# A vision tower on one core: low parts of the probabilities made by VectorE, the last batch's order and the expert stage's sum

## The edit

VectorE makes the low part of tile 7 in batches 0 to 2 and of tiles 3 to 7 in the last batch, with a semaphore of its own (`plo_vector`); GpSimd makes the others. `low_of` says which semaphore, and which count, stands for a tile; the ring's wait is now for the tile two before by that function.

In the last batch the class rows go between two score tiles near its start, the maxima of the class rows come ahead of the class keys, the value projection of the class column goes before the last values of batch 2, and the order on VectorE is a new one.

In the expert stage, `class_sums` moves from the end of attention to beside the first step; the weights' transposition and their copy for batch 1 move into batch 1; for all batches but the last the sum is split by VectorE into f16 high and low (`esplit`, in the place of `eterm`) and folded by two f16 products instead of one f32 product; and the class token's sum moves from step 7 to step 6 of the last batch.

```diff
+        esplit = eterm.bitcast(F16).rearrange("p (g n) -> p g n", g=2)
+        fold16 = sb("fold16", [128, D], F16)
-        KEY_AT = (2, 2, 1, 1)
-        CLASS_AT = (4, 4, 3, 3)
+        KEY_AT = (2, 2, 1, 2)
+        CLASS_AT = (4, 4, 3, 4)
-        LAST_SIDE = {2: "class rows", 4: "class scores", 6: "first norms"}
+        LAST_SIDE = {4: "class scores", 6: "first norms"}
+        LOW_ON_VECTOR = {(0, 7), (1, 7), (2, 7), (3, 3), (3, 4), (3, 5), (3, 6), (3, 7)}
+        def low_of(b, t):
+            n = b * TILES + t + 1
+            by_vector = sum(divmod(k, TILES) in LOW_ON_VECTOR for k in range(n))
+            return (plo_vector, by_vector) if (b, t) in LOW_ON_VECTOR else (plo_done, n - by_vector)
...
# ScalarE, exponentials
-                    elif b == B - 1 and t == 0:
-                        values_hi(B - 1)
+                    elif b == B - 1 and t == 3:
+                        square(N2, 128, TILES)
-                    act.wait_ge(plo_done, b * TILES + t + 1)
+                    if b * TILES + t >= P_RING:
+                        act.wait_ge(*low_of(*divmod(b * TILES + t - P_RING, TILES)))
-                    if b == B - 1 and t == 2:
-                        square(N2, 128, TILES)
+                    if b == B - 2 and t == TILES - 1:
+                        values_hi(B - 1)
...
# VectorE
+            def low_part(b, t):
+                dve.wait_ge(exp_done, b * TILES + t + 1 + SCORE_RING)
+                dve.wait_ge(lo_used, b * TILES + t + 1)
+                nc.vector.tensor_tensor(Plo[:, t % PART_RING, :], P32[:, t % P_RING, :], Phi[:, t % PART_RING, :],
+                                        ALU.subtract).then_inc(plo_vector, 1)
...
                 split_class_key(b + 1)
+                low_parts(b, TILES - 1, TILES)
             values_low(3)
             normalise(B - 2)
             second_centre(0)
+            class_row_maxima()
             class_key_rows(B - 1)
-            class_row_maxima()
             norm_variance(N2, 128, TILES)
+            low_parts(B - 1, 3, 4)
             second_scale(0)
+            low_parts(B - 1, 4, 5)
             second_centre(1)
+            low_parts(B - 1, 5, 6)
...
+            low_parts(B - 1, 6, 7)
             norm_again(0)
+            low_parts(B - 1, 7, TILES)
             gate_ranks(0)
+            norm_variance(N2 + 1, 128, TILES)
+            normalise(B - 1)
...
-            normalise(B - 1)
             gate_weights(0)
-            norm_variance(N2 + 1, 128, TILES)
             second_scale(1)
+            def split_sum(b):
+                dve.wait_ge(sum_ready, (b + 1) * (PAIRS - 1))
+                nc.vector.tensor_copy(esplit[:, 0, :], esum).then_inc(sum_hi, 1)
+                dve.wait_ge(sum_hi, b + 1)
+                nc.vector.tensor_tensor(esplit[:, 1, :], esum, esplit[:, 0, :], ALU.subtract).then_inc(sum_lo, 1)
...
-                    elif u == 7:
-                        class_token()
+                        if u == 6 and b == B - 1:
+                            class_token()
                         term(b, u // 2 - 1)
+                    if u == 1 and b == B - 1:
+                        split_sum(b - 1)
                     beside(b, u)
+                    if u == 1 and 0 < b < B - 1:
+                        split_sum(b - 1)
...
# GpSimd
-            low_parts(B - 1, 0, 2)
+            low_parts(B - 1, 0, 3)
             rstd(N2, 128, TILES)
-            low_parts(B - 1, 2, TILES)
+            low_parts(B - 1, 3, TILES)
...
# TensorE
+                        elif b == B - 1:
+                            class_rows()
                         scores(b, 3)
...
-                elif b == B - 1:
-                    class_sums()
                 values_low(b, TILES - 1)
...
-                    nc.tensor.matmul(to, esum[:, 128 * i:128 * i + 128], fold[:, :], start=True, stop=False)
+                    if b < B - 1:
+                        for g in range(2):
+                            nc.tensor.matmul(to, esplit[:, g, 128 * i:128 * i + 128], fold16[:, :], start=(g == 0), stop=False)
+                    else:
+                        nc.tensor.matmul(to, esum[:, 128 * i:128 * i + 128], fold[:, :], start=True, stop=False)
...
-                if u == 1:
+                if u == 0:
+                    class_sums()
+                elif u == 1:
...
-                    pe.wait_ge(sum_ready, b * (PAIRS - 1))
+                    pe.wait_ge(sum_lo, b)
                     fold_sum(b - 1)
```

More of the change, by code:

```diff
@@ L242, in build @@
         plo_done = sem("plo_done")
+        plo_vector = sem("plo_vector")
         hi_used = sem("hi_used")
@@ L289, in build @@
         sum_ready = sem("sum_ready")
+        sum_hi = sem("sum_hi")
+        sum_lo = sem("sum_lo")
         fold_done = sem("fold_done")
@@ L701, in beside @@
                         take_weights(0)
-                        square(N2 + 2, 128, TILES)
                     elif u == 3:
                         take_norm(1)
-                    elif u == 7:
-                        take_weights(1)
                     if u in (2, 4, 6, 7):
                         copy_spread(0, min(u // 2 - 1, 2) if u < 7 else 3)
+                    if u == 2:
+                        square(N2 + 2, 128, TILES)
                     return
+                if u == 0 and b == 1:
+                    take_weights(1)
                 if u == 0 and b < B - 1:
@@ L747, in _ @@
             nc.vector.tensor_tensor(fold[:, :], ic[:, 0:D], ic[:, D:2 * D], ALU.add).then_inc(ident16_set, 1)
+            nc.vector.tensor_tensor(fold16[:, :], ic[:, 0:D], ic[:, D:2 * D], ALU.add).then_inc(ident16_set, 1)
             for a in range(2):
@@ L920, in class_key_rows @@
             def class_key_rows(b):
-                dve.wait_ge(side_full[0], side(b, "key", 0))
+                dve.wait_ge(side_full[0], side(b, "key", 0) + (b == B - 1))
                 if b:
@@ L955, in class_row_maxima @@
             def class_row_maxima():
-                dve.wait_ge(side_full[0], side(B - 1, "key", 0) + 1)
+                dve.wait_ge(side_full[0], side(B - 1, "row", 0) + 1)
                 nc.vector.tensor_reduce(mcls[:, 0:2], ps[:, 6:8, :], AX_X, ALU.max).then_inc(rows_max, 1)
@@ L1032, in gate_weights, with low_parts @@
                 nc.vector.tensor_tensor(wcur[:, s, 1, 0:E], weights[:, s, :], wcur[:, s, 0, 0:E], ALU.subtract).then_inc(w_ready, 1)
+            def low_part(b, t):
[3 more added lines that the diff above has]
+                                        ALU.subtract).then_inc(plo_vector, 1)
+            def low_parts(b, first, last):
+                for t in range(first, last):
+                    if (b, t) in LOW_ON_VECTOR:
+                        low_part(b, t)
             dve.sem_inc(acc_free, 1)
@@ L1117, in term @@
                 dve.wait_ge(pair_done, b * PAIRS + p + 1)
-                if p > 0 and not (b == 0 and p == 1):
+                if p == 0 and b:
+                    dve.wait_ge(sum_lo, b)
+                elif p == 1 and b:
+                    dve.wait_ge(fold_done, b)
+                elif p > 1:
                     dve.wait_ge(sum_ready, b * (PAIRS - 1) + p - 1)
@@ L1129, in beside @@
                         second_centre(2)
-                    elif u == 1:
+                    elif u == 2:
                         norm_variance(N2 + 2, 128, TILES)
@@ L1133, in beside @@
                         norm_again(1)
+                    elif u == 4:
                         second_scale(2)
@@ L1244, in _ @@
                 nc.gpsimd.tensor_tensor(WB[:, part], w1f[:, part], WA[:, part], ALU.subtract).then_inc(w1_lo, 1)
-            pool.sem_inc(plo_done, P_RING)
             def split_gate_weights():
@@ L1262, in clear_transposed @@
                 pool.wait_ge(w1_lo, 4)
-                pool.wait_ge(plo_done, P_RING + 5 + 2 * k)
+                pool.wait_ge(plo_done, 5 + 2 * k)
                 nc.gpsimd.memset(wT[64:128, 2050 * k:2050 * k + 2050], 0.0).then_inc(wT_cleared, 1)
@@ L1271, in low_parts @@
                 for t in range(first, last):
+                    if (b, t) in LOW_ON_VECTOR:
+                        continue
                     pool.wait_ge(exp_done, b * TILES + t + 1 + SCORE_RING)
@@ L1461, in _ @@
             pe.wait_ge(ident_landed, 16)
-            pe.wait_ge(ident16_set, 2)
+            pe.wait_ge(ident16_set, 3)
             pe.wait_ge(ones_set, 5)
@@ L1520, in class_key_row_turn @@
                 pe.wait_ge(ckey_lo, b + 1)
+                if b == B - 1:
+                    pe.wait_ge(rows_max, 1)
                 own(b, "key", 0)
@@ L1554, in values_low @@
             def values_low(b, t):
-                pe.wait_ge(plo_done, b * TILES + t + 1 + P_RING)
+                pe.wait_ge(*low_of(b, t))
                 for i in range(TILES):
@@ L1627, in attend @@
                         first_scores(b + 1)
+                        if b == B - 2:
+                            project_values(B, TILES, 128)
                 if more:
@@ L1631, in attend @@
```

(20 more changed lines are left out.)

## The program it belongs to

```python
h = concatenate([cls_tok, tok(x)], axis=1)              # (4, 1025, 64)
h = h + attn(layernorm(h))
h = h + ffn(layernorm(h))

def attn(x):                                            # one head, d = 64
    attn = einsum('bse,bte->bst', Q, K) / sqrt(d)
    scores = softmax(attn + bias, axis=-1)              # bias: beta-weighted cosines of |s - t|
    return einsum('bst,bte->bse', scores, V)

def ffn(xf):                                            # 8 experts, 2 of them weighted, hidden 256
    top_w, top_i = top_k(xf @ Wg + bg, 2)
    w_dense = sum(one_hot(top_i, 8) * softmax(top_w)[..., None], axis=1)
    for e in range(8):
        out += w_dense[:, e:e+1] * (gelu(xf @ W1[e] + b1[e]) @ W2[e] + b2[e])
```

## The kernel as it stood

| | before |
|---|---|
| median of 3 runs | 321.68 us (319.09 to 321.96) |
| the profiled execution | 318.98 us, its span 317.2 us |
| TensorE busy (matmuls) | 274.9 us, 87% of the span |
| ScalarE | 190.8 us, 60% |
| VectorE | 183.1 us, 58% |
| GpSimd | 140.3 us, 44% |

### One profiled run, no edit

One profiled execution on the slowest core, in us unless ns is written; L12 is line 12 of the kernel. 1 busy time (PEld: TensorE's weight loads), 2 busy tenths in 40 slices (PEclk: granted clock), 3 DMA queues, 4 the chain that ended last, 5 costly groups with the idle time before them and its releaser, 6 DMA issues.

```text
span 317.2 us, 6111 instructions
## 1 busy us (share of the span) xinstructions
PE 274.9 (87%) x2509; PEld 131.6 (41%) x2509; DVE 183.1 (58%) x346; ACT 190.8 (60%) x222; POOL 140.3 (44%) x97
## 2 busy tenths in 40 slices
PE   1779999989776998978588989799999999999974
PEld 1744434256453564645455223235233523244323
DVE  3174687768765866748778647453771066262144
ACT  1032718298577778787485586684677467665710
POOL 1005221959995859854982222430533122230220
PEclk9999999999799999999789999999999999999999
DMA  7999971010001000000000000000100010001001
GB/s 172 278 348 350 213 112 38 0 36 2 0 3 34 3 0 2 2 3 2 0 2 2 1 2 0 2 0 11 24 1 0 2 33 2 0 1 35 0 2 33
DMA packets 18263, 13.90 MB, mean 44 GB/s; under 512 B 7836, under 2 KB 17438, under 8 KB 18236
## 3 DMA queue, kind: packets, MB, share of 16 engines
q1 hardware_dynamic: 13588, 9.06, 12.5%
q10 hardware_dynamic: 4648, 4.46, 5.0%
HBM read 11.68 MB, written 1.05 MB: 40 GB/s over the span
## 4 chain that ended last, share of the span: by engine, by line
PE 53%; POOL 14%; DVE 12%; issue 8%; ACT 5%; DMA 5%; SPq 2%; POOLq 0%; DVEq 0%
PE ps L1768 16%; POOL xs L1275 10%; PE ps L1748 7%; DMA xs<-x_dram 5%; PE ps L1750 4%; PE ps L1337 4%; PE ps L1531 3%; PE ps L1785 3%; PE ps L1778 2%; PE ps L1550 2%; DVE xs L1123 1%; PE ps L1367 1%; PE ps L1454 1%; POOL stats L1214 1%; PE ps L1504 1%
## 5 line engine op out<-in xcount | busy, mean ns | idle before, releaser
L1275 POOL TENSOR_TENSOR xs<-xs 128x1024 f16<-128x1024 f32 x32 | 69.6, 2193 | 17.0 <-ACT xs L632 14.3
L1307 POOL TENSOR_TENSOR xs<-xs 128x1024 f32<-128x1024 f32 x11 | 26.2, 2382 | 60.1 <-DVE xs L1123 60.1
L1123 DVE TENSOR_TENSOR xs<-ps,xs 128x512 f32<-128x512 f32 x30 | 19.3, 685 | 43.6 <-PE ps L1768 33.5
L694 ACT ACTIVATE xs<-ps,b_sb 128x1024 f32<-128x1024 f32 x32 | 33.9, 1110 | 15.9 <-PE ps L1751 15.9
L619 ACT ACTIVATE xs<-ps 128x1024 f16<-128x1024 f32 x32 | 32.9, 1027 | 10.1 <-PE ps L1531 10.0
L1748 PE MATMUL ps<-FA,WA 128*128 128x512 f16 x128 | 33.4, 381 | 4.3 <-ACT xs L632 1.5
L632 ACT ACTIVATE xs<-ps 128x1024 f32<-128x1024 f32 x32 | 32.9, 1027 | 5.7 <-POOL xs L1275 5.7
L931 DVE TENSOR_REDUCE mpart<-ps 128x1 f32<-128x512 f32 x48 | 31.4, 688 | 8.3 <-PE ps L1504 8.3
L1337 PE MATMUL ps<-xs,G 128*64 128x512 f32 (+1 forms) x160 | 31.4, 518 | 3.1 <-DMA xs<-x_dram 3.1
L1768 PE MATMUL ps<-xs,w_sb 128*64 128x512 f32 x128 | 30.8, 603 | 0.0
L694 ACT ACTIVATE QA<-ps,b_sb 128x1024 f32<-128x1024 f32 x16 | 17.0, 1111 | 14.8 <-PE ps L1751 14.6
(11 more groups left out here) (228 smaller groups left out, 556.2 us busy)
## 6 DMA issues: line engine op xcount, KB each, us to landing
xs<-x_dram ACTq DMA_DIRECT2D x3, 1024.0 KB, 17.4
xs<-x_dram SPq DMA_DIRECT2D x3, 1024.0 KB, 19.0
w1f<-w_dram SPq DMA_DIRECT2D x2, 512.0 KB, 16.1
out_dram<-h_tok SPq DMA_DIRECT2D x3, 256.0 KB
wf_sb<-wf_dram SPq DMA_DIRECT2D x1, 630.0 KB
xs<-x_dram SPq DMA_DIRECT2D x1, 576.0 KB, 8.9
xs<-x_dram ACTq DMA_DIRECT2D x1, 576.0 KB, 11.1
KA<-ktab_dram SPq DMA_DIRECT2D x4, 128.0 KB, 12.0
```

What stands on the lines that cost most here:

```text
L694: nc.scalar.activation(hid(x), banks(2 * (x % 2), 2), ACT.Gelu, bias=b1_sb[:, n:n + 1], scale=1.0 / WSCALE).then_inc(gelu_done, 1)
L1123: nc.vector.tensor_tensor((eterm if p else esum)[:, part], ps[:, 4 + k, :], wspread[:, p % 2, part], ALU.mult).then_inc(term_ready, 1)
L1275: nc.gpsimd.tensor_tensor(Plo[:, t % PART_RING, :], P32[:, t % P_RING, :], Phi[:, t % PART_RING, :], ALU.subtract).then_inc(plo_done, 1)
L1307: nc.gpsimd.tensor_tensor(esum, esum, eterm, ALU.add).then_inc(sum_ready, 1)
```

## Expected

It took a ring of ScalarE's second exponentials and TensorE waiting for low parts to pace the last attention batch. Gains of 5.5 + 2 + 2 + 1 less 1 made 9.5 us; it forecast 311.5 us, 306 to 317.

## Timing with the edit

The kernel now needs 3.9% less time.

The changed kernel takes 308.18 us (307.82 to 308.27), the one before 320.85 us (319.09 to 321.96) beside it: a ratio of 0.9608, 95% interval 0.9557 to 0.9659, or 12.7 us.

What follows compares the result with a forecast made beforehand.

Steps and rivals of the forecast that it cites:

- The sum of 9.5 us: Whole kernel: 5.5 for the last batch, 2 for eighth tiles, 2 class token, 1 fold, less 1 for extra VectorE operations.
- The last batch: Last attention batch: low parts 3 to 7 on VectorE end the last exponential near 159.5 instead of 165.0, gaining 5.5 us.
- The other way that the prediction feared: Low parts behind norms on VectorE come a microsecond or more later, split sum stalls TensorE: about 326 us; slower over 1%: 0.04.
- Its price of one low part on VectorE: Last attention batch: 1.4 us each with GpSimd silent, estimated at twice the elements of the 0.69 us subtraction.
- The eighth tiles of the other batches: Other three attention batches: they share 3.1 us of TensorE's waits; earlier low parts should give back about 2 us.
- The class token: Expert stage: making it earlier removes most of a 2.2 us TensorE wait, counted as 2 us.
- The fold: Expert stage: folding by two f16 products instead of one f32 product gains about 1 us.
- The two extra operations of VectorE per batch: Expert stage, three batches: free if finished before TensorE asks, perhaps 1 us lost where not.
- the weights' chain at the stage's start: Start of the expert stage: said to be about as long as before, with no term in the sum.

## Afterwards

### Why the prediction was right in its total, and in which steps it was not

The prediction was 311.5 us, 306 to 317, faster by over 1%: measured 308.18 us. Its total holds in good part by luck, because several terms erred in opposite directions. (The sum of 9.5 us, taken from the median of 321.68, gives 312.2; no term stands for the other 0.7.)

**The main cause, measured.** Of the 10.8 us between the two profiled executions, 7.7 lie in the last attention batch: from ScalarE's row of maxima to the first gelu it takes 24.0 us instead of 31.7. Two edits together make 5.0 of these, and neither makes any alone. With the last batch's low parts 3 to 7 moved to VectorE and nothing else, the kernel took 320.73 us beside 320.79; with GpSimd making tile 2's low part ahead of the norm's power and nothing else, 320.46 beside 321.58 (ratio 0.9912 to 1.0008); with both, 315.14 beside 321.58 (0.9797 to 0.9907). GpSimd takes its list in order: with the power ahead of tile 2's low part it stood 4.23 us for VectorE's variance, and ScalarE, and with it TensorE, waited for that low part. With the power behind tile 2's, tile 3's stands behind it, and four low parts then take 9.46 us on GpSimd beside VectorE's norms. With tile 2 ahead of the power and tiles 3 to 7 on another engine no low part is behind it. The other 2.7 us of the last batch come with the rest of its rearrangement, whose pieces were not tried one by one.

This division depends on the order in which the edits are added. With the whole change kept and only low parts 3 to 7 given back to GpSimd, the kernel took 311.75 us and the stretch 27.4: 4.3 of the 7.7 us without any of the batch's low parts on VectorE. There VectorE has the variance 11.4 us after the row of maxima, where the kernel before has it after 15.1, and GpSimd reaches the power without standing still. So an earlier variance is a second way out of the same wait; no run had it without tile 2's new place. And part of the 7.7 us is the clock: behind the wait TensorE was granted 0.50 from 155 to 160 us before, and 1.00 through the whole batch after. The prediction has no term for that.

**The last batch, forecast at 5.5 us.** The place was right: the prediction found the GpSimd low parts that were held back behind the power, and TensorE's 3.8 us wait for them. The step that failed is the attribution: it credited the move of low parts 3 to 7, and had tile 3's done by VectorE at 151.7 us, without seeing that tile 2's, the first of the five that GpSimd then made in 12.01 us, stays on GpSimd, so that all hangs on its place in GpSimd's list. The change did move it, by one edited line that the prediction does not name; the move to VectorE alone, as forecast, was worth nothing (320.73 us beside 320.79). The other way that the prediction feared, five low parts on VectorE that come later than GpSimd's because they stand behind the norms, did not show: TensorE's longest wait for one of them in that batch was 1.1 us.

**Its price of one low part on VectorE** was an estimate of 1.4 us with GpSimd silent; the row has 1.22. VectorE's f32 subtraction of 128x512 took 0.69 us with GpSimd silent and 2.60 in every kernel where a GpSimd low part ran beside it. The Trainium skill, "SBUF — State Buffer", section "SBUF: two separate sides", says that VectorE and GpSimd share one pair of ports by an exclusive lock: a VectorE operation needs it in a two-port mode, or with two SBUF inputs against a GpSimd operation that reads SBUF; whichever starts first holds it for its whole instruction. The trace agrees for the subtraction: with low parts 3 to 7 on VectorE and nothing else, one GpSimd low part ran from 153.74 to 155.86 us, and the subtraction that started at 153.82 ended at 156.42, 0.56 us behind it. A cast with a single input was slowed as well, 2.23 us against 0.43; whether it ran in a two-port mode no row shows.

**The eighth tiles of the other batches, forecast at 2 us, gave 0.9.** From the first batch's row of maxima to the last's it is 70.43 us after, 71.37 before, and 71.39 in the kernel with the low parts of the last batch alone. At like clocks the difference is as large. Granted 1.00 from 66 to 116 us, two kernels without the move took 71.37 and 71.39 us and two with it 70.43 and 70.44; granted 0.93, one without it took 72.47 and two with it 71.42 and 71.43. (The kernel before was granted 0.97 there.) No run moved these three low parts alone, so small edits beside them are in it. The prediction took TensorE's waits for these low parts, 3.1 us in three places, for time that could mostly be had. They shrank to one of 1.33 us, and under 1 us of time came of it; what took the rest was not followed.

**The class token, forecast at 2 us, gave 1.6:** from the last gelu to the end it is 15.96 us instead of 17.55.

**The fold, forecast at 1 us, gave 4.5: of the priced terms the one that was mis-sized most.** For one batch it took from 216.96 to 219.42 us, and takes from 212.25 to 213.20 now, 1.51 us less, three times. The second of the eight folds of that batch and what follows it, in TensorE's timeline before and then after:

```profile
217.29 0.41 PE L1785 MATMUL ps<-fold,xs 128*128 128x64 f32 x2
217.54 0.19 PE L1786 MATMUL ps<-B2A,w1f 128*128 128x64 f16 x1
...
212.38 0.22 PE L1839 MATMUL ps<-fold,xs 128*128 128x64 f16 x2
212.44 0.19 PE L1842 MATMUL ps<-B2A,w1f 128*128 128x64 f16 x1
```

From its start to the next start, one f32 product of 128x128 by 64 columns (two entries) stood 0.25 us in the row, and two f16 products 0.06, so one 0.03. With the f32 fold put back the stretch from the first to the last gelu grew by 4.4 us. The Trainium skill, "FP8 and Floating Point Precision", section "TensorE Precision Notes", says that a true f32 product takes four passes through the array; here it cost about eight times an f16 one, so four passes alone do not price it. The two extra operations of VectorE per batch, 0.69 and 1.22 us, cost TensorE no wait; the prediction had set 1 us for them.

**What it set at nothing: a new wait at the seam of batches 0 and 1 of the expert stage.** It had the weights' chain at the stage's start about as long as before, and no term for the order on VectorE behind it. The change is 9.65 us ahead just before it and 4.7 us ahead after it. The rows of TensorE's timeline in the changed kernel (start, duration, instruction, idle before):

```profile
195.73 3.68 PE L1820 MATMUL ps<-xs,w_sb 128*64 128x512 f32 x8 [3.60 <-DVE xs L1170]
199.34 1.74 PE L1800 MATMUL ps<-FA,WA 128*128 128x512 f16 x4
...
207.01 1.94 PE L1820 MATMUL ps<-QA,w_sb 128*64 128x512 f32 x8
```

TensorE idles 3.60 us for VectorE's weighted pair, which stands in VectorE's list behind the gate's ranks and weights; the eight products behind the wait take 3.68 us, at half clock, where such eight take 1.94 elsewhere. Before, TensorE waited 2.1 us at this seam, for the gate's weights. Putting the scaling of batch 2's norm back to its old step shortened the new wait to 2.1 us and left the time at 307.9 us (the profiled execution had a lower granted clock ahead of the seam); so the seam is a loss that the traces show, but its cause is only partly that edit, and no run settled the rest.

**The sum again,** with what was found: 7.7 + 0.9 + 1.6 + 4.5, and 1.2 for a shorter start of the expert stage (a lead of 8.47 us at the first gelu, 9.65 at the sixth pair of gelus), less 4.9 at the seam, is 11.0 us. The changed kernel reached the first batch's row of maxima 0.2 us later, which leaves the 10.8 between the profiles.

### What to carry to other kernels

When work moves off an engine that runs in program order, list what stays on it, and look at what the first remaining piece stands behind: the wait may belong to the order and not to the load, and then neither edit alone shows anything. Price a wait that a change removes by the stretch that it ends, not by the wait's own length: here 3.1 us of waits gave 0.9, and the one of 3.8 us ended a stretch that shrank by 7.7. Price small f32 products from their own rows, too: they can cost far more than the f16 ones beside them.

### What the runs showed of the hardware

TensorE's granted clock fell to half, 1.2 GHz, behind single long waits in both kernels. In the kernel before (stretches of the timeline, one core: us, busy times by engine, granted clock, DMA):

```profile
150.00:155.00 5.00, 1.15 (x16) 0.66 (x14) 2.93 (x3) 0.68 (x2) 4.64 (x4) 0.92 0.01 3
155.00:160.00 5.00, 5.00 (x100) 3.85 (x97) 4.96 (x3) 3.00 (x7) 5.00 (x3) 0.50 0.01 3
160.00:165.00 5.00, 3.77 (x75) 3.02 (x72) 4.51 (x4) 4.41 (x6) 4.17 (x2) 0.89 0.00 0
```

and in the changed kernel at the new wait:

```profile
190.00:195.00 5.00, 2.13 (x12) 0.54 (x10) 2.86 (x12) 3.08 (x4) 1.65 (x1) 0.90 0.00 0
195.00:200.00 5.00, 4.27 (x10) 1.13 (x11) 1.18 (x2) 0.00 (x0) 2.35 (x1) 0.50 0.01 3
200.00:205.00 5.00, 4.39 (x32) 1.75 (x31) 0.98 (x2) 3.01 (x3) 0.00 (x0) 0.92 0.00 0
```

TensorE had just stood still for 3.85 us in the first case and 3.60 us in the second, and the stretch behind the wait was granted 0.50 in both. So such a wait costs its own length and about 2.4 us more at the new seam: 3.68 - 1.94 for the eight products, and 1.74 - 1.04 for the four behind them, which take 1.04 at the full 2.4 GHz. In the kernel before with low parts 3 to 7 on VectorE and tile 2's ahead of the power, whose longest wait there is 1.1 us, the clock is 1.00 throughout the last batch. A long wait is not the only thing that a fall followed: in the profile of the change with the f32 fold TensorE was busy for all of the 5 us from 145 to 150 us, with no wait, and was granted 0.50 from 152 to 154; the changed kernel runs the same program there and was granted 1.00.

From 66 to 116 us, where the three kernels named here run the same program, the granted clock was 0.93 in the profiles of the kernel with the f32 fold and of the one with the scaling put back, and 1.00 in that of the changed kernel. The one with the scaling put back reached the last batch's row of maxima 1.05 us later than the changed kernel, at 135.46 instead of 134.41 us.
